# A transformer layer in one launch: a new order of the attention's slots, and row maxima from high parts with two heads in the two row halves of the array

### What does this kernel compute?

```python
h = take(W, x)                                   # (2, 1024, 256)
q, k, v = split(layernorm(h) @ wqkv)             # 16 heads of 64
q, k = rope(q) / sqrt(64), rope(k)
logits = einsum('bqhd,bkhd->bhqk', q, k) + causal_mask
h = h + einsum('bhqk,bkhd->bqhd', softmax(logits), v) @ wo
h = h + experts(layernorm(h))                    # router, top 2 of 8, silu(gate) * up, down
```

### Which lines change?

The heads of a pair change places in `stack`: its four blocks become q0, k0, k1, q1, with high parts of q0, k0, k1 in partitions 0 to 63 and of k0, k1, q1 in partitions 64 to 127, and the low parts of q1 and q0 in what is left. The row maxima contract 64 rows in place of 128 (high parts alone), head 0 on partitions 0 to 63 and head 1 on partitions 64 to 127; the mask's matmuls come after both. The loads of `stack` are four in place of three, with the same bytes. The slot table is new; both halves `f` of a projection, and both halves of the values' projection, run in one slot; within a slot the transposes of the context and of the maxima go ahead of the scores; on VectorE the low half of the context and the residual come one slot after TensorE's part, and the residual goes ahead of the maxima.

```diff
-QK_AT = (-45, -39)
-ROPE_AT = (-43, -37)
-SUM_AT = (-41, -35)
-HIGH_AT = (-39, -33)
-LOW_AT = (-37, -31)
-MAX_AT = {-26: 0, -25: 1, -24: 2, -23: 3, -21: 4, -20: 5, -19: 6, -16: 7, -15: 8, -14: 9, -11: 10, -10: 11}
-NEGATE_AT, ROWS_AT = -9, -8
-V_AT, VHIGH_AT, VLOW_AT = -5, -3, -2
+QK_AT = (-44, -37)
+ROPE_AT = (-43, -36)
+SUM_AT = (-41, -34)
+HIGH_AT = (-39, -32)
+LOW_AT = (-37, -30)
+MAX_AT = {-28: 0, -25: 1, -24: 2, -23: 3, -21: 4, -19: 5, -16: 6, -15: 7, -14: 8, -12: 9, -9: 10, -8: 11}
+NEGATE_AT, ROWS_AT = -7, -6
+V_AT, VHIGH_AT, VLOW_AT = -5, -4, -3
...
-CONTEXT_AT = {24: 0, 28: 1}
-OUTPUT_AT = {26: 0, 30: 1}
+CONTEXT_AT, CONTEXT_LOW_AT = {24: 0, 29: 1}, {25: 0, 30: 1}
+OUTPUT_AT, ADD_AT = {26: 0, 31: 1}, {27: 0, 32: 1}
...
-                sp.dma_start(stack[0:D, n % 3, :, half], scratch(n, 0, 0, 4, half)).then_inc(stack_in[c], 16)
-                sp.dma_start(stack[D:2 * D, n % 3, 0:2, half], scratch(n, 0, 0, 2, half)).then_inc(stack_in[c], 16)
-                sp.dma_start(stack[D:2 * D, n % 3, 2:4, half], scratch(n, 1, 2, 4, half)).then_inc(stack_in[c], 16)
+                sp.dma_start(stack[0:D, n % 3, 0:3, half], scratch(n, 0, slice(0, 3), half)).then_inc(stack_in[c], 16)
+                sp.dma_start(stack[D:2 * D, n % 3, 1:4, half], scratch(n, 0, slice(1, 4), half)).then_inc(stack_in[c], 16)
+                sp.dma_start(stack[0:D, n % 3, 3:4, half], scratch(n, 1, slice(3, 4), half)).then_inc(stack_in[c], 16)
+                sp.dma_start(stack[D:2 * D, n % 3, 0:1, half], scratch(n, 1, slice(0, 1), half)).then_inc(stack_in[c], 16)
...
             def max_piece(n, i):
...
                 for hh in range(2):
-                    mm = nc.tensor.matmul(ps[:, hh, 0:w], stack[:, n % 3, 2 + hh, qt * P:(qt + 1) * P],
-                                          stack[:, n % 3, hh, 512 * hf:512 * hf + w], start=True, stop=not diag)
-                    if diag:
+                    rows, q, k = ((slice(0, D), 0, 1), (slice(D, 2 * D), 3, 2))[hh]
+                    mm = nc.tensor.matmul(ps[:, hh, 0:w], stack[rows, n % 3, q, qt * P:(qt + 1) * P],
+                                          stack[rows, n % 3, k, 512 * hf:512 * hf + w], start=True, stop=not diag)
+                if diag:
+                    for hh in range(2):
                         mm = nc.tensor.matmul(ps[:, hh, w - P:w], identb[:], mask_q[:], start=False, stop=True)
...
             for g in range(FIRST_SLOT, END_SLOT):
...
+                for n, half in events(g, CONTEXT_AT):
+                    context(n, half)
+                if unit_at(g, ROWS_AT) is not None:
+                    max_rows(unit_at(g, ROWS_AT))
                 if 0 <= g < SLOTS * NU:
                     scores(g // SLOTS, g % SLOTS)
...
-                for c in range(2):
-                    for f in range(2):
-                        if unit_at(g - f, QK_AT[c]) is not None:
-                            project(unit_at(g - f, QK_AT[c]), c, f)
-                for n, half in events(g, CONTEXT_AT):
-                    context(n, half)
+                for n, c in events(g, {QK_AT[0]: 0, QK_AT[1]: 1}):
+                    project(n, c)
...
-                for c in range(2):
-                    if unit_at(g - c, V_AT) is not None:
-                        project_values(unit_at(g - c, V_AT), c)
+                if unit_at(g, V_AT) is not None:
+                    project_values(unit_at(g, V_AT))
...
+                for n, j in events(g, ADD_AT):          # VectorE
+                    residual(n, j)
                 for n, i in events(g, MAX_AT):
                     maximum(n, i)
-                for n, half in events(g, CONTEXT_AT):
+                for n, half in events(g, CONTEXT_LOW_AT):
                     context_low(n, half)
-                for n, j in events(g, OUTPUT_AT):
-                    residual(n, j)
```

More of the change, by code:

```diff
@@ L78 @@
 NORMAL_AT = {7: (0, 0), 17: (0, 1), 22: (1, 0), 27: (1, 1)}
-CONTEXT_AT = {24: 0, 28: 1}
-OUTPUT_AT = {26: 0, 30: 1}
-FIRST_SLOT, END_SLOT = QK_AT[0], SLOTS * (NU - 1) + max(OUTPUT_AT) + 1
-X_AT = {SLOTS * i + 15: 2 + i for i in range(2)}
+CONTEXT_AT, CONTEXT_LOW_AT = {24: 0, 29: 1}, {25: 0, 30: 1}
+OUTPUT_AT, ADD_AT = {26: 0, 31: 1}, {27: 0, 32: 1}
+FIRST_SLOT, END_SLOT = QK_AT[0], SLOTS * (NU - 1) + max(ADD_AT) + 1
+X_AT = {SLOTS * i + 16: 2 + i for i in range(2)}
 W_AT = {SLOTS * u + QK_AT[0] - 4: u for u in range(1, NP_)}
@@ L285, in store_rows, with scratch @@
                              tile[:, c]).then_inc(rows_stored[c], 16)
-            def scratch(n, a, b0, b1, columns):
-                return qk_rows[n % 2, a, b0:b1, :, :, columns].rearrange("b r f t -> (r f) b t")
+            def scratch(n, a, blocks, columns):
+                return qk_rows[n % 2, a, blocks, :, :, columns].rearrange("b r f t -> (r f) b t")
             def load_stacks(n, c):
@@ L301, in load_aug @@
                     sp.wait_ge(st_ready, SLOTS * (n - 1))
-                sp.dma_start(aug[0:D, n % 2, 0:2], scratch(n, 0, 2, 4, slice(0, S))).then_inc(aug_in, 16)
-                sp.dma_start(aug[0:D, n % 2, 2:4], scratch(n, 1, 0, 2, slice(0, S))).then_inc(aug_in, 16)
+                sp.dma_start(aug[0:D, n % 2, 0:2], scratch(n, 0, slice(0, 4, 3), slice(0, S))).then_inc(aug_in, 16)
+                sp.dma_start(aug[0:D, n % 2, 2:4], scratch(n, 1, slice(1, 3), slice(0, S))).then_inc(aug_in, 16)
             def max_row(n):
@@ L323, in _ @@
                     store_rows(n + 2, 0, 1)
+                    load_stacks(n + 2, 0)
                     store_rows(n + 2, 1, 0)
@@ L328, in _ @@
                     store_rows(n + 2, 1, 1)
-                    load_stacks(n + 2, 0)
                     load_stacks(n + 2, 1)
@@ L497, in x_transpose, with project @@
                 mm.then_inc(s_xtp, 1)
-            def project(n, c, f):
+            def project(n, c):
                 b, u = divmod(n, NP_)
                 tok = S * b + 512 * c
[L502 to L521, removed]
+                ps = pair_turn(("qk", n, c))
+                pe.wait_ge(w_low_ready, u + 1)
+                pe.wait_ge(s_xT, 2 * b + c + 1)
+                for f in range(2):
                     for kc in range(KC):
@@ L523, in project_values @@
                         for a, d in ((0, 0), (0, 1), (1, 0)):
-                            mm = nc.tensor.matmul(ps[:, c, i * P:(i + 1) * P], xT[:, a, kc, tok:tok + P],
+                            mm = nc.tensor.matmul(ps[:, f, :], w16[:, d, kc, u, P * f:P * (f + 1)],
+                                                  xT[:, a, kc, tok:tok + 512],
+                                                  start=(kc == 0 and a == 0 and d == 0), stop=(kc == KC - 1 and a == 1))
+                mm.then_inc(qk_ready, 1)
@@ L525, in project_values @@
+            def project_values(n):
+                b, u = divmod(n, NP_)
+                ps = pair_turn(("v", n, 0))
+                for i in range(BT):
+                    tok = S * b + P * i
+                    for kc in range(KC):
+                        for a, d in ((0, 0), (0, 1), (1, 0)):
+                            mm = nc.tensor.matmul(ps[:, i // 4, (i % 4) * P:(i % 4 + 1) * P], xT[:, a, kc, tok:tok + P],
                                                   w16[:, d, kc, u, 2 * P:3 * P],
@@ L526, in project_values @@
                                                   start=(kc == 0 and a == 0 and d == 0), stop=(kc == KC - 1 and a == 1))
-                if c == 1:
-                    mm.then_inc(v_ready, 1)
+                mm.then_inc(v_ready, 1)
             def max_piece(n, i):
@@ L533, in max_piece @@
                 if i == 0:
-                    pe.wait_ge(stack_in[0], 48 * (n + 1))
+                    pe.wait_ge(stack_in[0], 64 * (n + 1))
                 if qt == 4 and hf == 0:
-                    pe.wait_ge(stack_in[1], 48 * (n + 1))
+                    pe.wait_ge(stack_in[1], 64 * (n + 1))
                 diag = qt // 4 == hf
                 for hh in range(2):
-                    mm = nc.tensor.matmul(ps[:, hh, 0:w], stack[:, n % 3, 2 + hh, qt * P:(qt + 1) * P],
-                                          stack[:, n % 3, hh, 512 * hf:512 * hf + w], start=True, stop=not diag)
-                    if diag:
+                    rows, q, k = ((slice(0, D), 0, 1), (slice(D, 2 * D), 3, 2))[hh]
[3 more added lines that the diff above has]
+                    for hh in range(2):
                         mm = nc.tensor.matmul(ps[:, hh, w - P:w], identb[:], mask_q[:], start=False, stop=True)
@@ L558, in scores @@
                 ps = st_ps[s % 2]
-                nc.tensor.matmul(ps[:, 0:w], stack[:, n % 3, hh, kt * P:(kt + 1) * P], stack[:, n % 3, 2 + hh, q:q + w],
+                nc.tensor.matmul(ps[:, 0:w], stack[:, n % 3, 1 + hh, kt * P:(kt + 1) * P], stack[:, n % 3, 3 * hh, q:q + w],
                                  start=True, stop=False)
@@ L624, in _ @@
                     x_transpose(X_AT[g - 3])
-                for c in range(2):
```

(10 more changed lines are left out.)

### What did one profiled run look like?

How to read it: one execution, slowest core, us unless ns; L and a number is a source line. 1 busy time by engine, 2 the same in 40 slices (tenths; PEclk the granted TensorE clock), 3 DMA queues, 4 the chain that set the end, 5 groups by cost and what they waited for, 6 DMA issues and landing times. The chain is left out here.

```text
span 1198.5 us, 23916 instructions
## 1 busy us (share of the span) xinstructions
PE 879.2 (73%) x8914; PEld 627.9 (52%) x8915; DVE 661.1 (55%) x1111; ACT 540.6 (45%) x1142; POOL 577.8 (48%) x540
## 2 busy tenths in 40 slices
PE   2366878878878878878877878755005999999980
PEld 1133555555555555655655656645003777777760
DVE  4657456566656566666565666356742444444444
ACT  2125564555554554555554556648332233233220
POOL 6226474675674675675674675656681111111110
PEclk9668888989988989989898989975557999999995
DMA  4332328321321221321311311204661111111106
GB/s 149 101 88 76 75 71 212 94 66 46 81 71 28 80 61 38 81 63 36 81 54 36 90 53 37 98 25 125 234 222 45 39 44 39 39 44 39 39 27 214
DMA packets 71730, 94.24 MB, mean 79 GB/s; under 512 B 6784, under 2 KB 61312, under 8 KB 71392
## 3 DMA queue, kind: packets, MB, share of 16 engines
q1 hardware_dynamic: 65360, 79.57, 23.1%
q0 software_dynamic: 4176, 11.43, 2.7%
q10 hardware_dynamic: 2112, 2.10, 0.5%
HBM read 59.67 MB, written 33.33 MB: 78 GB/s over the span
## 5 line engine op out<-in xcount | busy, mean ns | idle before, releaser
L376 POOL TENSOR_TENSOR probs<-p,probs 128x512 f16<-128x512 f32 (+3 forms) x384 | 360.7, 956 | 275.9 <-ACT probs L426 275.2
L425 ACT ACTIVATE p<-st 128x512 f32<-128x512 f32 (+3 forms) x384 | 190.4, 496 | 269.2 <-PE st L564 149.1
L698 DVE TENSOR_REDUCE mx<-pair 128x2 f32<-128x1024 f32 (+1 forms) x192 | 182.3, 957 | 196.7 <-PE pair L542 170.2
L539 PE MATMUL pair<-stack 128*128 128x512 f16 (+3 forms) x384 | 111.7, 356 | 109.6 <-DVE rope_b L683 64.1
L426 ACT ACTIVATE probs<-st 128x512 f16<-128x512 f32 (+3 forms) x384 | 190.9, 497 | 0.0
L1138 POOL DMA_INDIRECT choice_y<-y_sb,store_index x39 | 37.4, 958 | 229.9 <-DVE y_sb L1214 229.9
L559 PE MATMUL st<-stack 128*128 128x512 f16 (+3 forms) x384 | 133.1, 348 | 19.7 <-ACT probs L426 19.7
L579 PEld LDWEIGHTS ctx<-v,probs 128*128 128x128 f16 x3456 | 131.1, 101 | 21.5 <-issue 4.8
L579 PE MATMUL ctx<-v,probs 128*128 128x65 f16 x3456 | 138.9, 198 | 3.9 <-DVE v L692 2.4
L561 PE MATMUL st<-aug 65*128 65x512 f16 (+3 forms) x384 | 134.9, 351 | 0.0
L539 PEld LDWEIGHTS pair<-stack 128*128 128x128 f16 x384 | 35.5, 103 | 145.9 <-DVE rope_b L683 75.9
(11 more groups left out here) (143 smaller groups left out, 1434.8 us busy)
## 6 DMA issues: line engine op xcount, KB each, us to landing
qk_rows<-high SPq DMA_DIRECT2D x32, 256.0 KB, 2.5
qk_rows<-low SPq DMA_DIRECT2D x32, 256.0 KB, 2.5
stack<-qk_rows SPq DMA_DIRECT2D x32, 256.0 KB, 3.7
stack<-qk_rows SPq DMA_DIRECT2D x64, 128.0 KB, 3.7
aug<-qk_rows SPq DMA_DIRECT2D x32, 256.0 KB, 4.0
w_in<-gate SPq DMA_DIRECT2D x8, 704.0 KB, 4.9
w_in<-up SPq DMA_DIRECT2D x8, 704.0 KB, 5.0
w_in<-down SPq DMA_DIRECT2D x8, 640.0 KB, 6.0
```

The costliest lines, as they stand in the source:

```text
L376: nc.gpsimd.tensor_tensor(p16[1][:, s // NPC, c:c + w], p32[:, s % RING, 0:w], p16[0][:, s // NPC, c:c + w], ALU.subtract).then_inc(plo_do ...
L425: nc.scalar.activation(p32[:, s % RING, 0:w], st_ps[s % 2][:, 0:w], ACT.Exp)
L539: mm = nc.tensor.matmul(ps[:, hh, 0:w], stack[:, n % 3, 2 + hh, qt * P:(qt + 1) * P], stack[:, n % 3, hh, 512 * hf:512 * hf + w], start=Tr ...
L698: nc.vector.reduce_max(mx[:, hf, :].rearrange("p (h q) -> p h q", h=2)[:, :, qt], pair_ps[PAIR["max", n, i] % 2][:, :, 0:w], AX.X).then_in ...
```

### What were the times without the change?

| what | before |
| --- | --- |
| median of 3 runs | 1202.49 us (1200.78 to 1207.07) |
| profiled execution: time, span | 1200.49 us, 1198.5 us |
| TensorE matmul busy | 879.2 us, 73% of the span |
| VectorE, ScalarE, GpSimd busy | 661.1, 540.6, 577.8 us |
| mean granted TensorE clock | 0.871 |
| row maxima, matmul L539 (x384) | 111.7 us busy, mean 356 ns |
| row maxima, reduction L698 (x192) | 182.3 us busy, mean 957 ns |

### What was predicted before the run?

The prediction took TensorE to bound the attention's steady part, with waits for VectorE filling most of the rest. Gains of 30 (maxima), 55 (waits) and 15 (clock) less 35 gave 65 us: 1138 us, between 1085 and 1182.

### Did it help?

The kernel now needs 5.7% less time.

| what | after |
| --- | --- |
| median of 4 runs | 1134.85 us (1133.14 to 1136.02), before 1202.09 us |
| ratio to before | 0.943, 95% interval 0.940 to 0.946 |
| profiled execution: span | 1133.6 us |
| mean granted TensorE clock | 0.892 |
| row maxima, matmul L536 (x384) | 66.2 us busy, mean 341 ns |

The account below looks back on a forecast made before the run.

Parts of the forecast that it names:

- That TensorE and its waits bound the steady part: Attention, 60 to 730 us: TensorE busy some 40 of every 50 us, a unit about 44 us, the rest mostly waits.
- The waits, 55 us to gain: Before maxima pieces: gaps before a PSUM tile's reuse remove most of TensorE's 84.7 us waiting for VectorE, say 55 us.
- The clock, 15 us: TensorE's matmuls: fewer long waits keep the granted clock higher and return perhaps 15 us.
- The maxima, 30 us to gain: Row maxima matmuls: both heads at once in row halves save 1.9 us a unit, some 30 us over 16.
- its strongest case for the other side: Attention: halves do not overlap, changes drain the array, as many waits made as removed; about 1218 us; chance of slower 0.07.
- What is given back, 35 us: Attention's slots: whole projections in one slot starve ScalarE and GpSimd and make new waits, perhaps 35 us lost.
- the wait before the transpose at its 22.6 us: Transpose of the maxima: only about one slot behind the last reduction, so its 22.6 us wait was left unchanged.

### Why the time came out as forecast, by a sum whose errors cancel

**The main cause.** The kernel is faster because the new slot table leaves more slots between a projection, or the values, and the next use of its PSUM tile, so that TensorE no longer waits there for VectorE. Those waits fell from 84.7 to 7.9 us, and with them gone the granted clock rose and the matmuls became shorter. With the new positions alone put into the old kernel (and, as in the changed kernel, one load of `stack` moved forward in its queue), it took 1083.24 us against 1200.61 us; TensorE's wait before the transpose of the maxima went there too, from 22.6 to 2.3 us. With three of the twelve maxima pieces pushed close behind their projections again, the changed kernel went from 1134.85 to 1182.29 us. The measured 1134.85 us is that gain of 117 us with some 52 us given back by the rest of the change.

**That TensorE and its waits bound the steady part: right.** A unit went from 44.96 to 40.76 us. Between the first and the last transpose of the maxima TensorE runs almost the same matmuls in every variant, and what the stretch lost is TensorE's idle and busy time: 40.5 us less standing still and 22.5 us shorter matmuls in the changed kernel, 68.3 us and 43.3 us with the positions alone.

**The waits, 55 us to gain: right in mechanism, too small.** 77 us of them went in the changed kernel; 40.5 us is what is left of it after the new waits.

**The clock, 15 us: right in direction, too small.** Over that stretch the mean granted clock rose from 0.90 to 0.95, and TensorE's busy time for the same work fell from 540.66 to 518.21 us; with full rows put back alone it was 513.65 us, so the row halves are not what shortened it. With the positions alone the clock was 0.98 and the busy time 497.38 us. That the clock falls behind a wait is seen before the change: twelve matmuls of the output took 1.47 us at a granted clock of 1.00 (413.06 to 414.53 us), and the same twelve took 2.77 us at 0.50 (424.45 to 427.22 us), about 1 us after a wait of 3.24 us. So a wait removed was worth more than its own length here, which the forecast counted too low: the positions alone brought 117 us, where it had 70 for waits and clock.

**The maxima, 30 us to gain: wrong.** The step that failed is "if both heads run at the same time in their row halves, half of that goes": it puts the cost of the changes between full and half rows at nothing. The heads do run at the same time, but each change between full and half rows costs about 0.1 us: the mask matmul's columns end at 428.56 us, the pair starts at 428.66, its columns end at 428.88, and the next matmul starts at 428.98. So a 512-column piece takes 0.42 us in halves, and 0.43 us with full rows. With full rows put back alone, the changed kernel took 1133.43 us, the same; with the row halves put alone into the old kernel it took 1212.51 us, 1.0% more. The Trainium skill, "TensorEngine Tiling (Array Packing)", section "Key Properties", says that changing the tiling mode drains TensorE; the 0.1 us on each side of a piece agree with it, and the page gives no figure for the cost. The forecast named such a drain in its strongest case for the other side. The loss at the changes came; that the halves would not overlap, and that as many waits would be made as were removed, did not.

**What is given back, 35 us: too small against the positions alone.** It was 52 us, and the place was only partly seen. VectorE's part (the low half of the context and the residual a slot later, the residual ahead of the maxima) cost 13 us (1134.85 to 1121.68 us with that put back), and the transposes ahead of the scores another 14 us (to 1107.42 us with those put back too). The last 24 us lie between that and the positions alone (1083.24 us), which also have each projection over two slots, full rows, the old block order and three loads. No run takes these apart. The largest difference between the two traces is TensorE's wait before the transpose of the maxima: 28.1 us with the whole values' projection behind it, 2.3 us with one half ahead of it. The forecast had whole projections starving ScalarE and GpSimd, with about 28 us of work each in a unit; by the trace it is 24.5 and 27.3 us, and whether they starved was not tested. It left the wait before the transpose at its 22.6 us; that it would grow to 34.9 us was not seen.

**The sum.** 30 us too much for the maxima, some 47 us too little for waits and clock (117 against 70), 17 us too little given back (52 against 35): the errors cancel, and the 65 us forecast met 67 us. That they cancel is luck: the time was right, and the account of it only in part.

**How the profile misleads here.** The busy time of the maxima's matmuls fell from 111.7 to 66.2 us. With full rows in the same schedule it was 97.5 us, and the kernel took the same time. Records that overlap count once in this sum, so it shows the overlap of the two heads, and not the time from the last full-row matmul before a piece to the first one behind it. Read such a gain from the starts of the neighbours.

### What carries over to other kernels?

Where two buffers are taken in turns, find in the list of waits the use whose reader the next turn waits for, and put other work between it and the next use of its buffer; one or two slots for three pieces were worth 47 us here. Look also at what stands behind an operation that waits for another engine: work that does not depend on it may fill the wait if it goes ahead of it (2.3 us of waiting against 28.1 us here, in two kernels that differ in other things too). When a change has several parts, time them apart: this one was faster by 67 us with 52 us of loss inside. Single pairs of small tiles among full-row matmuls lost their gain at the two changes; whether many in a row would pay was not tried.

### What was not expected of the hardware?

A change between full and half rows costs about 0.1 us each time, and around it no weight load is recorded ahead of its matmul. In the kernel after, the loads for the pair at 428.66 us are recorded at 428.65 us, and the load for the full-row matmul at 428.98 us, behind the halves, at 428.97 us; in the 0.23 us before it the weight load waits for nothing that the profile shows ("issue"):

```profile
428.65 0.10 PEld L536 LDWEIGHTS pair<-stack 64*128 64x128 f16 x2
428.97 0.10 PEld L557 LDWEIGHTS st<-stack 128*128 128x128 f16 x1 [0.23 <-issue]
```

With full rows the load for the matmul at 428.49 us is recorded at 428.27 us, 0.22 us ahead, while the pair still runs; why the loads do not come early around a change, the trace does not say:

```profile
428.00 0.15 PEld L536 LDWEIGHTS pair<-stack 128*128 128x128 f16 x2
428.27 0.10 PEld L557 LDWEIGHTS st<-stack 128*128 128x128 f16 x1
```
